# Cross-attention and ternary FFN: the loop written out per batch, with z on ScalarE and plain float32 for the first two batches

### What does this kernel compute?

```python
# x: (16, 112, 256); ctx: (16, 375, 256); all float32, D = 256
def xattn(s, c):
    q = einsum('bsd,ed->bse', s, Wq) + bq
    k = einsum('btd,ed->bte', c, Wk) + bk
    v = einsum('btd,ed->bte', c, Wv) + bv
    return softmax(einsum('bse,bte->bst', q, k)) @ v

def ffn(s):
    xn = (s - mean(s)) * rsqrt(var(s) + 1e-5) * gamma + beta
    scale = max(max(abs(xn)), 1e-8) / 127            # over the whole tensor
    xq = round(clip(xn / scale, -127, 127)) * scale
    mask = abs(w) > 0.7 * mean(abs(w))
    wq = sum(abs(w) * mask) / max(sum(mask), 1) * sign(w) * mask
    return einsum('bsi,oi->bso', xq, wq)

x = x + xattn(layernorm(x), ctx)
x = x + ffn(layernorm(x))
```

### What was edited?

The loops over ticks are replaced by a program that is written out for each batch.

- The buffers of the loaded transposed context go from 2 to 5, of its halves from 2 to 3, of the context from 2 to 4. The weights are loaded in more, smaller transfers, and x in five parts.
- Batches 0 and 1 are not split into halves: their queries and scores are plain float32 matmuls.
- Queries are made for groups of 2, 2, 4, 4 and 4 batches; x is normalised and transposed for two batches at a time.
- z of batches 0 to 12 is made by ScalarE, from a shift that VectorE forms. y is made, and its maximum taken, for two batches at a time.
- x plus the value bias is written straight into the residual's tile. The small additions of eps go from GpSimd to VectorE.
- The matmuls that were there only to keep TensorE busy remain at the start alone. The tail has nine pieces, cut as 1, seven times 2, and 1 batches, rounded by VectorE and ScalarE, with the offset taken off by two matmuls for each batch of a piece.

```diff
+    GROUPS = [(0, 2), (2, 4), (4, 8), (8, 12), (12, 16)]
+    RT, RC, RH = 5, 4, 3
+    UNITS = [(0, 2), (2, 4), (4, 6), (6, 8), (8, 10), (10, 12), (12, 14), (14, 15), (15, 16)]
+    Z_ON_DVE = 13
...
# TensorE
+            def project(g, m):
+                lo, hi = GROUPS[g]
+                n = (hi - lo) * SQ
+                if g == 0:
...
+                        last = nc.tensor.matmul(q_bank(g, m)[:, 0:n], qk_f[:, k, m * P:(m + 1) * P], xn_t_f[:, k, :],
+                                                start=(k == 0), stop=(k == KD - 1))
...
+            def scores(b):
...
+                if not split(b):
+                    pe.wait_ge(ctx_t_in[b % RT], 16 * (b // RT + 1))
+                    for k in range(KD):
+                        pe.wait_ge(q_hi_ready, k + 1)
+                        last = nc.tensor.matmul(to[0:SQ, 0:SK], q_f[:, k, cols], ctx_t_sb[:, b % RT, k * SK:(k + 1) * SK],
+                                                start=(k == 0), stop=(k == KD - 1))
...
+            for t in range(3, B):
+                scores(t + 1)
+                if t in PROJECT_AT:
+                    project(*PROJECT_AT[t])
+                transpose_probs(t)
+                attend(t - 1)
+                if t in XN_AT:
+                    transpose_xn(XN_AT[t])
+                if t < B - 1:
+                    transpose_z(t - 2)
+                context_of(t)
...
# ScalarE
+            def normalise(b):
+                if not 0 <= b < Z_ON_DVE:
+                    return
+                act.wait_ge(shift2_ready, b + 1)
+                at_least(act, z_in_psum, b - 1)
+                nc.scalar.activation(z[:, b % 2, :], x1_sb[:, b, :], ACT.Identity, bias=shift2[:, b:b + 1],
+                                     scale=rstd2[:, b:b + 1]).then_inc(z_ready, 1)
...
+            for t in range(3, B):
+                high_o(t - 1)
+                normalise(t - 2)
+                high_ctx_t(t + 3)
+                if t in Q_AT:
+                    high_q(*Q_AT[t])
+                copy_probs_t(t)
+                exponentials(t + 1)
+                if t in XN_AT:
+                    high_xn(XN_AT[t])
...
+                if t % 2 == 1 and t < B - 1:
+                    affine((t - 3) // 2)
...
# VectorE
+            def shift(b):
...
+                nc.vector.scalar_tensor_tensor(out=shift2[:, b:b + 1], in0=mv2[:, b, 0:1], scalar=-1.0, in1=rstd2[:, b:b + 1],
+                                               op0=ALU.mult, op1=ALU.mult).then_inc(shift2_ready, 1)
...
+            for t in range(3, B):
+                shift(t - 2)
+                low_o(t - 1)
+                normalise(t - 2)
...
+                negative_max(t + 1)
+                if t in Q_AT:
+                    low_q(*Q_AT[t])
+                row_reciprocal(t)
+                residual(t - 1)
+                x1_aggregate(t - 1)
```

More of the change, by code:

```diff
@@ L176, in at_least, with q_bank, q_cols @@
         def at_least(eng, semaphore, n):
[L178 to L190, removed]
+            if n > 0:
+                eng.wait_ge(semaphore, n)
         def after_piece(semaphores, by, n):
-            name = next(e for e, pairs in by.items() if n in pairs)
+            name = next(e for e, pieces in by.items() if n in pieces)
             return semaphores[name], by[name].index(n) + 1
[L197 to L215, removed]
-        def landed(b, par):
-            return 16 * (b // 2 + 1) if isinstance(b, int) else 8 * (b - par) + 16
-        def y_cols(b, k):
-            if isinstance(b, int):
-                return y_t[:, k, b * SQ:(b + 1) * SQ]
-            return y_t[:, k, bass.ds(b * SQ, SQ)]
+        def q_bank(g, m):
+            return (ps_q, {0: ps_o, 1: ps_z, 2: ps_xn}.get(g, ps_q))[m]
+        def q_cols(b):
+            lo = GROUPS[group(b)][0]
+            return slice((b - lo) * SQ, (b - lo + 1) * SQ)
         block = stack.enter_context(nc.Block())
@@ new lines, in _ @@
+            load_ctx(0)
+            sp.dma_start(wv_sb[:, :], wv).then_inc(wv_in, 16)
+            load_ctx_t(2)
+            sp.dma_start(bv_all[:, :], bv.partition_broadcast(SQ)).then_inc(bv_in, 16)
+            load_ctx(1)
+            load_x(2)
+            load_ctx_t(3)
+            load_ctx(2)
+            load_ctx_t(4)
+            sp.dma_start(wf_sb[:, :], wf).then_inc(wf_in, 16)
+            load_ctx(3)
+            load_x(3)
+            load_ctx_t(5)
+            load_x(4)
+            for b in range(4, B):
+                if b + 2 < B:
+                    load_ctx_t(b + 2)
+                load_ctx(b)
@@ new lines, in _ @@
+            pool.wait_ge(half_ready, 1)
+            root_x(0)
+            low_qk(0)
+            low_qk(1)
+            root_x(1)
+            low_ctx_t(2)
+            add_bv(0)
+            root_x(2)
+            add_bv(1)
+            low_ctx_t(3)
+            root_x(3)
+            root_x1(0)
+            add_bv(2)
+            low_ctx_t(4)
+            root_x1(1)
+            low_ctx_t(5)
+            root_x(4)
+            add_bv(3)
+            ROOT_AT = {3: 5, 6: 6, 7: 7}
+            for t in range(3, B + 1):
+                low_ctx_t(t + 3)
+                root_x1(t - 1)
+                if t in ROOT_AT:
+                    root_x(ROOT_AT[t])
+                add_bv(t + 1)
@@ L360, in scores @@
-            def scores(t, other):
-                if have(t + 1, 0, B - 1):
-                    at_least(pe, ctx_t_lo_ready, t + 2)
-                    at_least(pe, probs_ready, t)
-                    for i, (q, c) in enumerate(((q_t_hi, ctx_t_hi), (q_t_hi, ctx_t_lo), (q_t_lo, ctx_t_hi))):
-                        for k in range(KD):
-                            if i != 1:
-                                at_least(pe, q_t_hi_ready if i == 0 else q_t_lo_ready, t + 1 - other + 1 + k)
-                            last = nc.tensor.matmul(ps_scores[other][0:SQ, 0:SKE], q[:, k, other, :], c[:, other, k, :],
-                                                    start=(i == 0 and k == 0), stop=(i == 2 and k == KD - 1))
-                    last.then_inc(scores_ready, 1)
@@ new lines, in scores @@
+            def scores(b):
+                if b >= B:
+                    return
+                at_least(pe, probs_ready, b - 1)
+                g, cols, to = group(b), q_cols(b), ps_sc[b % 2]
+                if not split(b):
+                    pe.wait_ge(ctx_t_in[b % RT], 16 * (b // RT + 1))
+                    for k in range(KD):
+                        pe.wait_ge(q_hi_ready, k + 1)
+                        last = nc.tensor.matmul(to[0:SQ, 0:SK], q_f[:, k, cols], ctx_t_sb[:, b % RT, k * SK:(k + 1) * SK],
+                                                start=(k == 0), stop=(k == KD - 1))
+                else:
+                    if b == 2:
+                        pe.wait_ge(pad_ready, 2)
+                    pe.wait_ge(ctx_t_hi_ready, splits(b))
+                    for i, (q, c) in enumerate(((q_hi, ctx_t_hi), (q_lo, ctx_t_hi), (q_hi, ctx_t_lo))):
+                        if i == 2:
+                            pe.wait_ge(ctx_t_lo_ready, splits(b))
+                        for k in range(KD):
+                            if i < 2:
+                                pe.wait_ge(q_hi_ready if i == 0 else q_lo_ready, 2 * (g - i) + k + 1)
+                            last = nc.tensor.matmul(to[0:SQ, 0:SKE], q[:, g % 2, k, cols], c[:, b % RH, k, :],
+                                                    start=(i == 0 and k == 0), stop=(i == 2 and k == KD - 1))
+                last.then_inc(scores_ready, 1)
@@ new lines, in transpose_probs, with context_of @@
+            def transpose_probs(b):
+                if b >= B:
+                    return
+                pe.wait_ge(probs_ready, b + 1)
+                at_least(pe, probs_t_ready, b)
+                for j in range(KT):
+                    last = nc.tensor.transpose(ps_pt[0:TP, j * SQ:(j + 1) * SQ], probs[:, b % 2, j * TP:(j + 1) * TP],
+                                               ident[0:SQ, 0:SQ])
+                last.then_inc(probs_t_in_psum, 1)
+            def context_of(b):
+                if b >= B:
+                    return
+                pe.wait_ge(probs_t_ready, b + 1)
+                pe.wait_ge(ctx_in[b % RC], 32 * (b // RC + 1))
+                if b == 0:
+                    pe.wait_ge(q_hi_ready, KD)
+                at_least(pe, o_lo_ready, b)
+                for m in range(KD):
+                    for j in range(KT):
+                        last = nc.tensor.matmul(ps_o[:, m * SQ:(m + 1) * SQ], ctx_sb[:, b % RC, j * D + m * P:j * D + (m + 1) * P],
+                                                probs_t[:, b % 2, j * SQ:(j + 1) * SQ], start=(j == 0), stop=(j == KT - 1))
+                last.then_inc(o_in_psum, 1)
@@ new lines, in attend @@
+            def attend(b):
+                if not 0 <= b < B:
+                    return
+                if b == 0:
+                    pe.wait_ge(wv_lo_ready, 1)
+                pe.wait_ge(o_hi_ready, b + 1)
```

(136 more changed lines are left out.)

991 lines of the change are left out of this document (438 added, 553 removed).

### Where does the old version spend its time?

The page is one execution under the profiler, slowest core; times in us unless marked ns, Lnnn a source line. Parts: engine busy times, 40 slices in busy tenths (PEclk is TensorE's granted clock), DMA queues, the critical chain, the costliest instruction groups (busy, mean ns, idle before and its releaser), DMA issues.

```text
span 109.7 us, 2525 instructions
## 1 busy us (share of the span) xinstructions
PE 97.3 (89%) x713; PEld 88.5 (81%) x713; DVE 90.4 (82%) x237; ACT 61.6 (56%) x160; POOL 67.5 (62%) x116
## 2 busy tenths in 40 slices
PE   6969869979969699989998998999999999899940
PEld 6958759969949699869988997979999989878510
DVE  0255996788899999999999999999999888779730
ACT  4013938935640849557693966768593465518220
POOL 4042463856987675878688687957977552207440
PEclk9999999999999999999999999999999999999998
DMA  3999679996135817253737455375604400000775
GB/s 78 276 342 356 170 197 305 229 282 198 68 70 213 261 31 174 106 149 131 197 99 264 129 151 141 139 207 158 195 9 140 126 15 0 0 6 8 236 259 167
DMA packets 6856, 17.23 MB, mean 157 GB/s; under 512 B 976, under 2 KB 1312, under 8 KB 6848
## 3 DMA queue, kind: packets, MB, share of 16 engines
q1 hardware_dynamic: 6848, 17.13, 53.0%
HBM read 15.29 MB, written 1.84 MB: 156 GB/s over the span
## 4 chain that ended last, share of the span: by engine, by line
DVE 35%; PE 29%; issue 17%; POOL 5%; ACT 4%; DMA 3%; DVEq 2%; POOLq 1%; ACTq 0%
PE ps_o_t L428 6%; DVE xn L659 5%; PE ps_att L401 4%; DVE q_t_lo L643 4%; PE ps_scores L368 4%; DMA x_sb<-xr 3%; DVE stats L727 3%; DVE x_sb L763 3%; DVE z L652 3%; DVE stats L668 3%; PE ps_scores L446 3%; DVE neg_max L689 3%; PE ps_q_t L388 2%; DVE xn_t_lo L636 2%; DVE mv L672 2%
## 5 line engine op out<-in xcount | busy, mean ns | idle before, releaser
L298 POOL TENSOR_TENSOR ctx_t_lo<-ctx_t_sb,ctx_t_hi 128x750 fp32r<-128x750 f32 x15 | 24.8, 1650 | 1.7 <-ACT ctx_t_hi L528 1.7
L428 PE MATMUL ps_o_t<-probs_t,ctx_sb 125*128 125x112 f32 x192 | 24.0, 275 | 0.0
L428 PEld LDWEIGHTS ps_o_t<-probs_t,ctx_sb 125*128 125x128 f32 x192 | 22.7, 192 | 0.0
L548 ACT ACTIVATE probs<-ps_scores,neg_max 112x375 f32<-112x375 f32 x16 | 9.2, 574 | 15.3 <-DVE neg_max L689 15.3
L652 DVE TENSOR_SCALAR z<-x_sb,mv,rstd 112x256 f32<-112x256 f32 (+1 forms) x16 | 16.4, 1026 | 1.4 <-issue 1.1
L555 ACT ACTIVATE y_t<-ps_z_t,wvf_sb,gamma_n 128x112 f32 (+1 forms) x31 | 12.3, 456 | 3.5 <-PE ps_z_t L419 2.6
L309 POOL TENSOR_TENSOR ve<-mv,eps 112x1 f32<-112x1 f32 x16 | 3.6, 227 | 16.0 <-DVE mv L672 16.0
L315 POOL TENSOR_TENSOR xbv<-x_sb,bv_all 112x256 f32<-112x256 f32 x16 | 13.3, 834 | 0.0
L528 ACT CAST ctx_t_hi<-ctx_t_sb 128x750 fp32r<-128x750 f32 x16 | 13.3, 829 | 0.0
L659 DVE TENSOR_SCALAR xn<-x_sb,mv,rstd 112x256 f32<-112x256 f32 (+1 forms) x16 | 12.3, 769 | 1.1 <-POOL rstd L311 1.0
L541 ACT ACTIVATE q_t_hi<-ps_q_t,qk_b 128x224 fp32r<-128x224 f32 x15 | 5.9, 444 | 9.2 <-PE ps_q_t L388 9.2
(11 more groups left out here) (142 smaller groups left out, 235.6 us busy)
## 6 DMA issues: line engine op xcount, KB each, us to landing
ctx_t_sb<-ctx_t SPq DMA_DIRECT2D x16, 375.0 KB, 3.2
ctx_sb<-ctx SPq DMA_DIRECT2D x16, 336.0 KB
out<-out_sb SPq DMA_DIRECT2D x7, 224.0 KB, 2.7
x_sb<-xr SPq DMA_DIRECT2D x2, 448.0 KB, 7.4
x_sb<-xr SPq DMA_DIRECT2D x1, 672.0 KB, 7.3
ctx_sb<-ctx SPq DMA_DIRECT2D x16, 39.0 KB
wvf_sb<-wvf SPq DMA_DIRECT2D x1, 514.0 KB, 8.1
wqk_sb<-wqk SPq DMA_DIRECT2D x1, 513.0 KB, 4.4
```

The costliest lines, as they stand in the source:

```text
L298: nc.gpsimd.tensor_tensor(ctx_t_lo[:, par, :, 0:SK], ctx_t_sb[:, par, :].rearrange("p (k t) -> p k t", k=KD), ctx_t_hi[:, par, :, 0:SK].bi ...
L428: last = nc.tensor.matmul(ps_o_t[:, m * SQ:(m + 1) * SQ], ctx_sb[:, par, j, m * P:(m + 1) * P], probs_t[:, par, j, :], start=(j == 0), sto ...
L548: nc.scalar.activation(probs[:, other, :], ps_scores[other][0:SQ, 0:SK], ACT.Exp, bias=neg_max[:, other:other + 1], accum_out=row_sum[:, o ...
```

### How fast was the old version?

| | |
|---|---|
| median of 3 runs | 111.61 us (110.9 to 113.46) |
| the profiled execution | 111.47 us |
| its span | 109.7 us |
| busy: PE, DVE, POOL, ACT | 89%, 82%, 62%, 56% of the span |
| chain that ended last, by engine | DVE 35%, PE 29%, issue 17%, POOL 5%, ACT 4%, DMA 3% |
| HBM read and written | 15.29 and 1.84 MB |

### What happened to the run time?

The kernel now needs 7.6% more time.

The changed kernel took 119.88 us (median of 4 runs, 118.48 to 120.82), where the kernel before took 111.25 us beside it (110.31 to 113.46). The ratio is 1.076, with an interval of 1.061 to 1.092: slower by 7.6%. Some executions of a kernel take over 1.5% longer than its fastest: the medians count them, the ratios and intervals leave them out.

A forecast was written before the change was run, and what follows sets the result against it. VectorE was taken to set the pace, TensorE close behind. The start was to gain 4 us, the loop 3 to 4, the tail about 1 at most either way: about 8 us in sum, giving 104 us, between 99.5 and 109.5.

The forecast's parts named there:

- The first residual: Start of the kernel: plain float32 for two batches and deeper rings bring the first residual at 22 to 23 us, 4 sooner.
- The gain of the start carried to the end: From first residual onward: the start's 4 us counted in full in the sum of about 8 us.
- The ticks: Loop over batches: z off VectorE gains only its gap to TensorE, some 0.4 us over nine batches, 3 to 4 in all.
- The estimate of 4.4 us of TensorE's work for a batch with queries: Loop: TensorE's chain pieces with the transposes take 4.4 us a batch while queries run, 3.6 once they are done.
- The tail: End of the kernel: moves about 1 us at most either way, as the chain of maximum, rounding and store stays.
- The rival named: ScalarE, given z, holds back TensorE's copies: 0.5 us more in each of 13 batches, about 113.5 us; chance of slower 0.09.
- z's mean of 1.03 us: Middle of the run before the change: z is the largest VectorE group, 1.03 us on average.

### Why the forecast of a gain was wrong

**The main cause.** Both kernels make the residual of each of the 16 batches once, and its starts serve as milestones. The written-out program runs each engine's list in a fixed order, and in that order the engines wait for one another, above all between the first and the third residual: 19.3 us instead of 9.6, which is 9.7 of loss against 5.1 won before. So the third residual began at 40.84 us instead of 36.22. With the start reordered, TensorE's waits there filled by matmuls that nobody reads, and GpSimd's low half of one context held back until VectorE's x was made, it began at 37.39 us: of the 4.62 us of delay 3.45 were gone, and the kernel took 117.4 us instead of 119.9. With the start reordered, queries made for two batches at a time, ScalarE's rounding of the context moved behind the copies that TensorE needs, six filling matmuls, and GpSimd's low half of the context left out but for 2 columns, the kernel took 111.4 us. TensorE's matmuls for the reference were all still there. The last of these parts takes work off GpSimd, so the 8.5 us are not order alone; by itself it brought 1.6 us at the median (118.3 us, one execution of four at 115.3). What a new order of the ticks gives with all of GpSimd's work done, no run shows.

**The first residual, right.** Forecast at 22 to 23 us, 4 us sooner, since plain float32 drops the chain of splits and deeper rings bring data earlier; it came at 21.54, 5.1 us sooner, and at 22.3 to 22.4 in three more runs with the same start up to there. Which part of the change brought this, no run separates. For x the second reason did not hold: its slowest load took 16.0 us from issue to landing, where the kernel before had 8.8.

**The gain of the start carried to the end: the step that failed.** The forecast took the steady pace to begin at the first residual, and so put the waits of the new order behind it at nothing. In fact three things follow it there. VectorE's x for the next two batches took 2.32 us beside GpSimd, where 0.73 is its time alone. The low half of the second batch's attention input (o_lo) stood in VectorE's list behind a shift that waited for two roots on GpSimd, and TensorE idled 1.84 us. And TensorE, busy 4.47 of 8 us, dropped to 1.2 GHz, where the context product took 2.77 instead of 1.49 us; with the waits filled, the clock stayed at 2.4 GHz and the stretch took 17.25 us. Besides, the queries of four batches stand ahead of the third residual in one lump, two batches more than the kernel before had made by then; at 1.36 us for the queries of two batches in the chain of the kernel before, I estimate 1.4 us of the loss as work done early. No run bears this out: with the queries made for two batches at a time the stretch still took 19.27 us. With the order changed, the waits filled and GpSimd held back, it took 15.95 us.

**The ticks: the mechanism right, the size wrong.** z left VectorE, and VectorE's busy time in nine ticks fell from 41.67 to 36.39 us, 4.04 a batch, where the forecast had well below 4. The forecast drew 3 to 4 us from that, 0.4 us a batch. Its own figures do not give this: 4.45 us a batch before the change, less the 4.4 that it estimated for TensorE while queries run, leave 0.05. In the traces TensorE was busy 41.56 us in these ticks, and 40.90 before, so there was 1 to 2 us to win from 42.56 at most. Even the run that took 111.4 us needed 41.49 for them, at 40.56 busy. And the changed kernel did not reach that floor: the time in which TensorE was not busy rose from 1.66 to 3.45 us, and the stretch to 45.01, 2.45 us of loss instead of a gain. The estimate of 4.4 us of TensorE's work for a batch with queries was a little small; the ticks show 4.5 to 4.6 on average.

**The tail, nearly right.** Forecast within 1 us either way; it grew by 1.2. No run was aimed at it.

**The rival named, wrong in its part but not in kind.** The forecast's way to a loss was ScalarE, loaded with z, holding back TensorE's copies, 0.5 us a tick, 113.5 us in all. (Its terms give less: 104 us and 13 times 0.5 are 110.5.) TensorE waited for such a copy 1.7 us in all in the ticks. With z back on VectorE the kernel took 131.9 us, 12 us more than after the change, part of it perhaps by TensorE's clock, which averaged 0.90 in the ticks; so z on ScalarE was a gain. The fixed order on ScalarE does matter through what it starts: with the rounding of the context put before z, GpSimd's 1.64 us fell on VectorE's x, and the kernel took 130.9 us.

**Why single cures did little.** Alone, the order of the start (120.4 us), queries for two batches (121.4), matmuls that fill TensorE's waits (118.3) and GpSimd's lighter work (118.3) gave at most 1.6 us each at the median. In two of them the next wait is seen to take the place of the one removed: with the start reordered TensorE waited 2.33 us for x beside GpSimd, with the queries in pairs 4.0 us for ScalarE's copies. How the 8.5 us of all these together, with the rounding moved, divide stays open.

### What carries over to other kernels?

Work taken off the busiest engine is worth at most the gap to the next one: take the busy times of both over the same milestones, here 41.67 us of VectorE and 40.90 of TensorE in 42.56, before a gain is put down. A first result that comes sooner is not a gain until the steady pace follows it, so read the first ticks of a rewritten order one by one. When several waits stand side by side in fixed lists, removing one shows little; a run of all cures together shows whether the waits or the work hold the time, and only then is it worth splitting. Such a run should leave all of the work in, which the one here did not.

### What did the runs show of the hardware?

Some of VectorE's operations stood still while GpSimd worked. In the run with z back on VectorE, z took 2.48 us from 47.07 to 49.55, where 0.40 is its shortest; GpSimd's two operations beside it, 0.73 and 1.64 us back to back, ended at 49.40, 0.15 us before z. The forecast had taken z's mean of 1.03 us in the kernel before as its work, while the shortest z there took 0.40: by that, some 0.4 us of the mean was work. The Trainium skill, page "SBUF — State Buffer", section "Who interferes with whom", says that a VectorE instruction in a two-port mode and a GpSimd one exclude each other, and the other "fully blocks". The 2.48 us agree with the blocking; that z ran in such a mode no run here shows.

Not every operation of VectorE stood still. In the changed kernel the statistics of x, which read and write SBUF too, took their usual 0.39 us in the middle of GpSimd's low half, and the small sum of variance and eps (ve) behind them, 0.17 us elsewhere, took 0.68 and ended with it:

```profile
32.79 1.65 POOL L262 TENSOR_TENSOR ctx_t_lo<-ctx_t_sb,ctx_t_hi 128x750 fp32r<-128x750 f32 x1
...
33.13 0.39 DVE L717 BATCH_NORM_STATS2 stats<-x_sb 112x6 f32<-112x256 f32 x1
...
33.78 0.68 DVE L725 TENSOR_SCALAR ve<-mv 112x2 f32<-112x2 f32 x1
```

The shift for z, on one column, took 0.15 us at its shortest and 0.68 at the median of the ticks, beside the addition on GpSimd. Moving an operation to ScalarE thus left a small one on VectorE that paid the same wait.
